# Interleaved contraction rows, and the second pass's columns loaded 32 partitions at a time

### What is the reference?

```python
# layer 1 (bias 5.0 on the expert named by itok), layer 2 without that bias, with b_base
base   = einsum('btd,od->bto', x, W)
logits = einsum('btd,ed->bte', x, Wr)          # + 5.0 * one_hot(itok) in layer 1
gates  = scatter(softmax(top2(logits)))
h      = einsum('btd,erd->bter', x, A)
y      = base + 2.0 * einsum('bter,bte,eor->bto', h, gates, B)
out    = x + layer2(layer1(x))
```

### What does the change do?

Before, row block k of `s1` and of `m2b` holds the contraction rows 128k+p on partition p. After, it holds the rows 4p+k. The arrays in HBM keep their layout. A load of `s1` reads the same columns of 128 rows, but of every fourth row: its row pitch in HBM goes from 4,128 to 16,512 bytes, with as many runs of the same length. `m2b` lies in HBM as [p, k, c] for row 128k+p, so its load becomes four transfers on the same queue and semaphore, each into 32 partitions, with four runs of 1 KB a partition where it was one of 4 KB. Its two waits go from 16 to 64. Casts, subtractions and matmuls are as before, in shapes and order.

```diff
         def sync_program(sp):
 
+            s1_rows_d = s1_d.rearrange("k p c -> (k p) c").rearrange("(p k) c -> k p c", k=KC)
             for n, (k, a, b) in enumerate(S1_LOADS):
-                sp.dma_start(s1[:, k, a:b], s1_d[k, :, a:b]).then_inc(in_s1[n], 16)
-            sp.dma_start(m2b, m2b_d).then_inc(in_m2b, 16)
+                sp.dma_start(s1[:, k, a:b], s1_rows_d[k, :, a:b]).then_inc(in_s1[n], 16)
+
+            m2b_rows_d = m2b_d.rearrange("(q k) n c -> n q k c", k=KC)
+            for n in range(KC):
+                q = P // KC
+                sp.dma_start(m2b[n * q:(n + 1) * q], m2b_rows_d[n]).then_inc(in_m2b, 16)
             sp.dma_start(m1[:], m1_d).then_inc(in_m1, 16)
...
-            act.wait_ge(in_m2b, 16)
+            act.wait_ge(in_m2b, 16 * KC)
...
-            dve.wait_ge(in_m2b, 16)
+            dve.wait_ge(in_m2b, 16 * KC)
```

### Where does the old version spend its time?

One profiled execution on the slowest core, in us unless ns is written; L12 is line 12 of the kernel. 1 busy time (PEld: TensorE's weight loads), 2 busy tenths in 40 slices (PEclk: granted clock), 3 DMA queues, 4 the chain that ended last, 5 costly groups with the idle time before them and its releaser, 6 DMA issues.

```text
span 71.8 us, 1113 instructions
## 1 busy us (share of the span) xinstructions
PE 68.7 (96%) x398; PEld 60.1 (84%) x398; DVE 51.2 (71%) x128; ACT 32.8 (46%) x60; POOL 10.9 (15%) x15
## 2 busy tenths in 40 slices
PE   5999999999999999999999999999999999999970
PEld 2269999999999999999888888877888787888960
DVE  0065489459999999999999882796887524069940
ACT  5165585389989994496534235021024080000050
POOL 4000000000000000000000009970000399400000
DMA  0879999981000000000000000000000000007877
GB/s 8 280 279 346 404 400 422 438 342 34 0 0 0 0 5 0 0 0 0 0 0 0 9 0 0 0 0 5 0 0 0 0 9 0 0 0 294 332 292 250
DMA packets 3173, 7.45 MB, mean 104 GB/s; under 512 B 608, under 2 KB 992, under 8 KB 2912
## 3 DMA queue, kind: packets, MB, share of 16 engines
q1 hardware_dynamic: 3168, 7.38, 27.3%
HBM read 5.28 MB, written 2.10 MB: 103 GB/s over the span
## 4 chain that ended last, share of the span: by engine, by line
PE 96%; ACT 1%; issue 0%
PE ps L504 25%; PE ps L506 24%; PE ps L505 24%; PE ps L611 4%; PE ps L626 4%; PE ps L630 3%; PE ps L629 3%; PE ps L592 2%; PE ps L602 2%; PE ps L619 2%; PE ps L604 1%; ACT xt L316 1%
## 5 line engine op out<-in xcount | busy, mean ns | idle before, releaser
L196 POOL TENSOR_TENSOR xt<-xt,s 128x512 f32<-128x512 f32 x8 | 10.0, 1288 | 50.4 <-DVE gated L405 50.4
L330 DVE TENSOR_TENSOR s_l<-s,s_h 128x1024 fp32r<-128x1024 f32 (+6 forms) x12 | 10.1, 867 | 5.9 <-ACT s_h L256 5.8
L251 ACT COPY s<-ps 128x512 f32<-128x512 f32 x8 | 4.7, 587 | 15.1 <-PE ps L506 15.1
L504 PE MATMUL ps<-cw,xt_h 128*128 128x272 f32 x32 | 9.3, 289 | 0.0
L505 PE MATMUL ps<-cw,xt_h 128*128 128x272 f32 x32 | 9.2, 288 | 0.0
L506 PE MATMUL ps<-cw,xt_l 128*128 128x272 f32 x32 | 9.2, 287 | 0.0
L420 DVE SCALAR_TENSOR_TENSOR xt<-ps,bias,xt 128x512 f32<-128x512 f32 x7 | 4.9, 748 | 3.4 <-PE ps L506 3.4
L256 ACT CAST s_h<-s 128x392 fp32r<-128x392 f32 (+4 forms) x8 | 4.6, 596 | 4.0 <-DMA s<-in_s 3.8
L505 PEld LDWEIGHTS ps<-cw,xt_h 128*128 128x128 f32 x32 | 6.0, 189 | 0.0
L506 PEld LDWEIGHTS ps<-cw,xt_l 128*128 128x128 f32 x32 | 6.0, 188 | 0.0
L504 PEld LDWEIGHTS ps<-cw,xt_h 128*128 128x128 f32 x32 | 6.0, 188 | 0.0
(11 more groups left out here) (123 smaller groups left out, 173.1 us busy)
## 6 DMA issues: line engine op xcount, KB each, us to landing
xt<-in_xt SPq DMA_DIRECT2D x2, 1024.0 KB, 9.2
out<-xt SPq DMA_DIRECT2D x7, 256.0 KB, 2.0
s<-in_s SPq DMA_DIRECT2D x2, 516.0 KB, 5.8
m2b<-in_m2b SPq DMA_DIRECT2D x1, 512.0 KB, 7.0
s<-in_s SPq DMA_DIRECT2D x1, 324.0 KB, 4.3
m<-in_m SPq DMA_DIRECT2D x1, 272.0 KB, 7.2
s<-in_s SPq DMA_DIRECT2D x1, 260.0 KB, 2.8
s<-in_s SPq DMA_DIRECT2D x1, 256.0 KB, 3.0
```

Of the source, the lines that this page charges most:

```text
L196: nc.gpsimd.tensor_tensor(result[:, h, j, :], result[:, h, j, :], terms[:, n, :], ALU.add).then_inc(x_plus, 1)
L251: nc.scalar.copy(terms[:, n, :], ps[:, bank, :]).then_inc(term_out, 1)
L330: return nc.vector.tensor_tensor(out, whole, hi.bitcast(f32), ALU.subtract)
L504: nc.tensor.matmul(out, lhs[0], rhs[0], start=start, stop=False, skip_group_check=again)
```

### How long did it take before?

| | before |
|---|---|
| median of 3 runs | 72.65 us |
| the profiled execution | 73.11 us |
| its span | 71.8 us |
| PE busy | 68.7 us (96%) |
| DVE busy | 51.2 us (71%) |
| ACT busy | 32.8 us (46%) |
| TensorE's granted clock | 1.00 in every stretch asked for, 0 to 28 us |

### What did the forecast say?

TensorE was taken to set the end, with 96% of the span. s1's 0 to 0.2 us, with m2b's delay absorbed, on 72.65 gave about 72.75 us; range 72.4 to 73.6.

### Did it help?

Change in run time: +1.0%.

The change makes the kernel slower. Ratio to the kernel before: 1.0102, 95% interval 1.0073 to 1.013. Over all 22 executions of each, the medians are 74.0 us (73.1 to 76.42) after and 73.0 us (72.57 to 73.41) before; the ratio is smaller than that of these medians because executions more than 1.5% above the fastest of their own kernel are left out of it, and of the changed kernel these are 10, the profiled one among them. The profiled execution after took 74.44 us, with a span of 73.1 us, against 73.11 and 71.8 before.

A forecast was written before the change was run, and what follows sets the result against it.

The forecast's parts named there:

- That m2b lands 0.3 to 1.0 us late: m2b's load, 512 KB in 1 KB runs with three more issues of some 0.4 us: lands 0.3 to 1.0 us later.
- That a delay of m2b up to 1.3 us costs nothing: From m2b's landing to TensorE's transposes: waits absorb a delay up to about 1.3 us, so the time is unchanged.
- two rooms: 0.67 us before ScalarE's first eviction at 13.79, and nearly 0.9 us before TensorE's transposes of gated values at 43.15.
- That s1 costs 0 to 0.2 us: s1's loads, same runs at another pitch: a shift of the first piece reaches the end; 0 to 0.2 us expected.
- only 0.45 us of room: s1's second block: VectorE finishes its low part at 7.91 us, TensorE loads the weight at 8.36.
- The slow side: Slow reads make s1's second block 1 us late, m2b 2 us; each costs 0.6 to 0.7; slower by over 1%: 0.20.

### Why was the prediction wrong?

The prediction expected no change, about 72.75 us. The changed kernel's median is 74.0 us, against 73.0 before.

The main cause: `m2b`, the second pass's columns, now comes in four transfers into 32 partitions each and lands later than the kernel can absorb. ScalarE casts its high part, VectorE subtracts its low part, and both stand ahead of the first pass's evictions in these engines' lists, so a late `m2b` makes the evictions late. In the profiled execution the cast starts 2.45 us later than before (13.01 against 10.56); 1.18 us of that is absorbed, the first eviction starts 1.27 us later, and the span is 1.3 us longer. With the four transfers alone and `s1` loaded as before the kernel took 73.59 us, ratio 1.013 (1.0049 to 1.0212), as much as the whole change at 1.0102 (1.0073 to 1.013). With the change's row pitch of `s1` alone it took 72.97 us, ratio 1.0008.

**That m2b lands 0.3 to 1.0 us late: too little, and this is the step that failed.** The prediction priced runs of 1 KB, and the four transfers only as three more issues on a queue that is ahead of the data. For the runs it was right: with the spread `s1` rows kept and the 1 KB runs loaded in one transfer into 128 partitions, `m2b` was cast 0.86 us later than before, and the kernel took 72.99 us, ratio 1.0031 (0.9993 to 1.0068). With four transfers into 32 partitions and runs of 4 KB instead, `m2b` was cast 2.76 us later, and the kernel took 74.08 us, ratio 1.0145 (1.0058 to 1.0232). So what costs is the loading in four pieces of 32 partitions, which the prediction put at nearly nothing. The profiled execution of the change took 74.44 us; at the median of 74.0, 1.0 us above before, `m2b` would be about 2.2 us late, an estimate from the 1.18 us that are absorbed.

With these four pieces the packets take longer: for the same bytes, in nearly as many packets, loads and stores together, they held all 16 DMA engines for 21.9 us (four transfers, runs of 4 KB) against 19.6 before. The Trainium skill's page "SBUF — State Buffer", section "Door 1: The DMA port swizzle", says that a transfer's bandwidth depends on how many of the SBUF ports its partitions reach, and that 32 partitions reach 8 of 16, with a bound of about 218 GB/s. No run here shows that bound: from 10 to 12 us, with other loads in the same stretch, the whole change moved 230 GB/s and the four transfers alone 307, against 406 before, and no run tells the partitions of a transfer from the number of transfers.

**That a delay of m2b up to 1.3 us costs nothing: near the measured 1.18 us, but by luck.** The prediction named two rooms, 0.67 us at the first eviction and 0.9 us at the gates' transposes; their sum is 1.57, not 1.3. The first exists. The second does not help, because the router's sums come earlier and wait for the same lists: for the low part of `x`'s second half from VectorE, and for a ScalarE copy that before ended at 31.62 us for a weight load at 31.67. In its place stands a room of 0.56 us that the prediction did not count: VectorE used to come to `m2b`'s low part 1.28 us after the cast began, because it was still busy with `s1`, and comes 0.72 us after it when `m2b` is late. So the delay that was forecast would have cost nothing, and the 0.86 us above did cost nothing. It was shown by queueing `m2b` later in the kernel before, in one transfer: the cast came 2.78 us later, the first eviction 1.60, and the span grew by 1.6 us, where 0.9 us of further room would have left 0.7. In all eight traces the span ends 57.12 to 57.21 us after VectorE's first subtraction of an eviction. The chain of waits before named TensorE for 96% of the span; it follows one engine back as long as nothing releases it measurably late, and says nothing of a second list that arrives 0.05 us in time.

**That s1 costs 0 to 0.2 us: right for the pitch alone.** The first piece was cast at 3.56 us before and after. The second block's low part came 0.69 us later (7.30 against 6.61), and TensorE's weight load no later (8.26 against 8.36). The prediction had read only 0.45 us of room there; it took the end of both of the block's subtractions, while that load needs the first, which by itself takes 0.83 us and ended at 7.44 (6.61 + 0.83). The last block's cast starts at 10.75 us after the change, 9.33 before, and 9.79 or 9.60 with only one half of the change, and with both halves TensorE waited about half a microsecond for that block's low part. That wait does not set the time in this trace: ScalarE then stood idle 1.01 us for `m2b`. Why that block came so late stays open.

**The slow side as the prediction put it** (`m2b` 2 us late and `s1`'s second block 1 us late, 73.9 us) came near in `m2b`'s delay and in the time, with a fifth of the chances. It had the wrong reason, a low rate of spread rows and small runs, and in part luck: half of its cost was to come from the second block, which cost nothing.

### What carries over to other kernels?

Before a delay is called absorbed, follow the delayed engine's list to the first place where another engine waits for it, not to a later one that looks roomy; a consumer that is served 0.05 us in time shows no wait in any table. Price a load by how it is cut into transfers and partitions, and not by the length of its runs alone: here four transfers into 32 partitions cost 1.0 to 1.5%, while runs four times shorter in one transfer into all 128 landed within the room and cost nothing measurable. When spans differ, subtract the start of the suspected list's first instruction: a constant difference over all variants tells where the time entered.

### What did the hardware show that was not expected?

The DMA share reads as full while the rate falls: from 10 to 12 us it is 1.13 to 1.15 at 307 and 230 GB/s, against 1.00 at 406 before. So the share says that packets are under way, not how fast they are. And when `m2b` was only queued later, all its neighbours into 128 partitions, the stretch from 10 to 12 us also fell to 241 GB/s, at a share of 0.89, and `m2b` landed 0.9 us later than the old rate had it:

```profile
10.00:12.00 2.00, 2.00 (x13) 2.00 (x12) 1.75 (x3) 0.44 (x2) 0.00 (x0) 1.00 0.89 241
```

That dip is not explained here, and it shows that a low rate in one stretch does not by itself point to 32 partitions.
